# Layer norm, K and V as one pipeline over 16 token blocks, and the group term by four 32-row matmuls

**Profile.** The page is one execution under the profiler, slowest core; times in us unless marked ns, Lnnn a source line. Parts: engine busy times, 40 slices in busy tenths (PEclk is TensorE's granted clock), DMA queues, the critical chain, the costliest instruction groups (busy, mean ns, idle before and its releaser), DMA issues.

```text
span 2893.6 us, 32507 instructions; the slowest of 8 cores (2861.6 to 2893.6 us)
## 1 busy us (share of the span) xinstructions
PE 2589.9 (90%) x13228; PEld 1241.1 (43%) x13228; DVE 791.6 (27%) x1181; ACT 370.2 (13%) x490; POOL 79.5 (3%) x154
## 2 busy tenths in 40 slices
PE   2336778888987999999999999999999999999999
PEld 1222335556455344444444444444444444444444
DVE  3432223444346102301401420230141042123013
ACT  2430004445032000000000000000000000000000
POOL 0000000000000000000000000000000000000000
PEclk9998889999997799999999999999999999999999
DMA  4321111112623433444344334334334333443425
GB/s 130 91 59 22 23 22 31 30 23 49 140 68 53 79 68 69 73 75 73 60 79 75 68 70 80 71 66 82 73 61 78 73 70 69 75 77 60 80 44 149
DMA packets 36787, 198.22 MB, mean 69 GB/s; under 512 B 4770, under 2 KB 5026, under 8 KB 20450
## 3 DMA queue, kind: packets, MB, share of 16 engines
q0 software_dynamic: 21424, 159.66, 30.5%
q1 hardware_dynamic: 15218, 36.48, 4.1%
HBM read 347.38 MB, written 8.39 MB: 123 GB/s over the span
## 4 chain that ended last, share of the span: by engine, by line
PE 84%; DVE 7%; issue 3%; ACT 3%; DMA 1%; DVEq 0%; SPq 0%; ACTq 0%
PE PS L662 43%; PE PS L680 21%; PE PS L438 4%; PE PS L471 4%; PE PS L567 3%; PE PS L641 2%; PE PS L423 2%; PE PS L509 1%; PE PS L497 1%; ACT AR L1009 1%; DMA AR<-x_perm 1%; DVE AR L969 1%; DVE AR L779 1%; DVE AR L771 1%; ACT AR L1018 1%
## 5 line engine op out<-in xcount | busy, mean ns | idle before, releaser
L662 PE MATMUL PS<-AR 128*128 128x512 bf16 x5632 | 1245.3, 385 | 13.1 <-DVE AR L969 13.1
L662 PEld LDWEIGHTS PS<-AR 128*128 128x128 bf16 x5632 | 557.4, 99 | 701.5 <-issue 86.9
L680 PE MATMUL PS<-AR 128*128 128x512 bf16 x2816 | 628.6, 379 | 3.5 <-DVE AR L982 3.5
L982 DVE TENSOR_TENSOR AR<-PS,AR 128x1024 bf16<-128x1024 f32 x88 | 107.8, 1225 | 1155.6 <-ACT AR L1101 1155.6
L680 PEld LDWEIGHTS PS<-AR 128*128 128x128 bf16 x2816 | 266.3, 98 | 357.4 <-issue 51.7
L1101 ACT ACTIVATE AR<-PS 128x1024 bf16<-128x1024 f32 x88 | 90.0, 1023 | 1755.0 <-PE PS L662 1755.0
L994 DVE SCALAR_TENSOR_TENSOR AR<-PS,AR 128x512 f32<-128x512 f32 x256 | 192.2, 751 | 356.5 <-PE PS L680 356.5
L423 PE MATMUL PS<-AR 128*128 128x128 f32 x256 | 62.1, 423 | 151.9 <-DVE AR L727 134.1
L1036 ACT ACTIVATE AR<-PS,AR 128x896 bf16<-128x896 f32 (+7 forms) x196 | 148.9, 784 | 263.5 <-PE PS L497 256.5
L969 DVE TENSOR_TENSOR AR<-PS,AR 128x1024 bf16<-128x1024 f32 x128 | 154.9, 1216 | 2.3 <-PE PS L641 1.4
L438 PE MATMUL PS<-AR 128*128 128x512 bf16 x512 | 127.8, 416 | 22.9 <-DVE AR L744 17.9
(11 more groups left out here) (99 smaller groups left out, 811.3 us busy)
## 6 DMA issues: line engine op xcount, KB each, us to landing
AR<-wgu POOLq DMA_DIRECT2D x88, 1024.0 KB, 8.6
AR<-wdn POOLq DMA_DIRECT2D x32, 1408.0 KB, 11.3
AR<-x_perm SPq DMA_DIRECT2D x32, 512.0 KB, 4.2
AR<-Wq POOLq DMA_DIRECT2D x16, 512.0 KB, 5.2
AR<-Wo POOLq DMA_DIRECT2D x4, 2048.0 KB, 18.8
AR<-x_perm SPq DMA_DIRECT2D x32, 256.0 KB, 3.2
out<-AR SPq DMA_DIRECT2D x32, 256.0 KB, 2.7
AR<-Wk POOLq DMA_DIRECT2D x4, 512.0 KB, 7.3
```

The source lines that it names most:

```text
L662: ins = nc.tensor.matmul(ps[:, tc * 512:(tc + 1) * 512], GU[n % 3][:, w, hh, :], XG[:, hh * 1024 + tc * 512: hh * 1024 + tc * 512 + 512], ...
L680: ins = nc.tensor.matmul(BANK[4 + k % 4], APR[:, it * 1024 + tt * 128: it * 1024 + tt * 128 + 128], DN[m % 2][:, it, :], start=(it == 0), ...
```

**Old kernel.**

- time, median of 3 runs: 2913.7 us (2875.85 to 3173.16)
- the profiled execution: time, span of its slowest core: 2895.16 us, 2893.6 us
- busy over the span: TensorE, VectorE, ScalarE: 90%, 27%, 13%
- 0 to 200 us, slices of 40 us: TensorE busy: 3.9, 13.1, 14.1, 11.6, 13.6 us
- 214 to 414 us: TensorE, VectorE, ScalarE busy; granted TensorE clock: 146.4, 48.1, 9.1 us; 0.82 of full
- DMA share of 16 engines, 0 to 40 us and 40 to 80 us: 0.64, 0.29
- granted TensorE clock, mean of the core: 0.965

**Computes.**

```python
# x: (4, 2048, 2048) f32; 16 heads of 128, 4 K/V heads
h = layernorm(x)
q, k, v = rope(h @ Wq), rope(h @ Wk), h @ Wv
scores = q @ k.T / sqrt(128) + alibi          # causal
x = x + (softmax(scores) @ v) @ Wo
h2 = layernorm(x)
w_e = top-8 of softmax(h2 @ gate_w.T)         # 64 experts = 8 groups of 8
flat = w_e[:, inv_map]
soft = softmax(where(flat == 0, -1e9, flat), -1)          # (N, 8, 8)
xg = h2[:, None, :] + einsum("ngi,ghi->ngh", soft, mask_up_w)  # the group term
a = silu(xg_g @ gate_g.T) * (xg_g @ up_g.T)               # for each group g
x = x + sum over g of flat.sum(-1)[:, g] * (a_g @ down_g.T)
```

**Change tried.** The stage up to Q becomes one loop of 21 steps: in step s TensorE transposes block s in bf16, does V of block s - 3 (weights moving, 512 wide, so that V comes out token-major and is only copied), the rotation of K unit s - 5 and the 16 matmuls of K unit s - 4 (a 512-token chunk of one K head). Each x block is one DMA of 2,048 features; the statistics are `bn_stats` on VectorE, the normalisation is one ScalarE activation to bf16, and ScalarE also evicts the transposes and V. All weights of K and V are loaded at the start, ahead of the constants and the rotary tables. The group term takes 32 mask rows (four groups) at a time, replicated on four quarters of the partitions, and does two feature slices by four matmuls of 32 rows into four banks; it runs after every fourth down tile, and each pair waits for both adds of the pair before.

```diff
+        for tt in range(16):
+            if tt >= 4:
+                sy.wait_ge(x_normed, tt - 3)
+            sy.dma_start(out=XL[tt % 4], in_=x_r[tt]).then_inc(x_ld[tt % 4], 16)
+            if tt == 1:
+                for dst, src in CONSTS:
+                    sy.dma_start(out=dst, in_=src).then_inc(const_ld, 16)
+            if tt == 3:
+                sy.dma_start(out=COS2K, in_=dr["COS2_K"]).then_inc(tab_ld, 16)
+                sy.dma_start(out=SIN2K, in_=dr["SIN2_K"]).then_inc(tab_ld, 16)
...
+        for k in range(2):
+            gp.dma_start(out=WV[k], in_=dr["Wv"][k]).then_inc(wv_ld, 16)
+        for kv in range(4):
+            gp.dma_start(out=WK[:, kv, :, :], in_=dr["Wk"][kv]).then_inc(wk_ld, 16)
         gp.dma_start(out=INVF[0:1, 0:64], in_=dr["inv_flat"]).then_inc(inv_ld, 16)
-        for n in range(8):
-            if n >= 2:
-                gp.wait_ge(kv_mm, n - 1)
-            src = dr["Wk"][n] if n < 4 else dr["Wv"][n - 4]
-            gp.dma_start(out=WKV[n % 2].rearrange("p (hh q) -> p hh q", q=128),
-                         in_=src).then_inc(wkv_ld[n % 2], 16)
-        gp.wait_ge(x_tposed, 32)
+        gp.wait_ge(v_mm, 16)
...
+        def x_transpose(tt):
+            te.wait_ge(x_normed, tt + 1)
+            for half in range(2):
+                n = 2 * tt + half
                 if n >= 2:
                     te.wait_ge(xln_done, n - 1)
                 for j in range(8):
-                    ins = nc.tensor.transpose(PS[2 + hc][:, j * 128:(j + 1) * 128],
-                                              XLNORMP[tt % 2][:, j * 128:(j + 1) * 128], IDNF)
+                    hh = 8 * half + j
+                    ins = nc.tensor.transpose(XBANK[half][:, j * 128:(j + 1) * 128],
+                                              XN[tt % 2][:, hh * 128:(hh + 1) * 128], IDNB)
                 ins.then_inc(x_tposed, 1)
...
+        def v_tile(tt):
+            te.wait_ge(xln_done, 2 * tt + 2)
+            if tt == 0:
+                te.wait_ge(wv_ld, 32)
+            if tt >= 2:
+                te.wait_ge(v_done, tt - 1)
+            for hh in range(16):
+                ins = nc.tensor.matmul(BANK[2 + tt % 2], XLN[:, hh * 2048 + tt * 128:hh * 2048 + tt * 128 + 128],
+                                       WV[hh // 8][:, hh % 8, :], start=(hh == 0), stop=(hh == 15))
+            ins.then_inc(v_mm, 1)
+
+        def k_unit(u):
+            c, kv = u // 4, u % 4
+            if u == 0:
+                te.wait_ge(wk_ld, 64)
+            if u >= 2:
+                te.wait_ge(k_raw, u - 1)
+            te.wait_ge(xln_done, 8 * c + 8)
+            for hh in range(16):
+                ins = nc.tensor.matmul(BANK[4 + u % 2], WK[:, kv, hh, :],
+                                       XLN[:, hh * 2048 + c * 512:hh * 2048 + c * 512 + 512],
+                                       start=(hh == 0), stop=(hh == 15))
+            ins.then_inc(k_mm, 1)
+
+        def k_rotate(u):
+            te.wait_ge(k_raw, u + 1)
+            if u >= 2:
+                te.wait_ge(k_sin, u - 1)
+            nc.tensor.matmul(BANK[6 + u % 2], JROT, RAW[:, (u % 2) * 512:(u % 2) * 512 + 512],
+                             start=True, stop=True).then_inc(k_rot, 1)
+
+        for s in range(21):
+            if s < 16:
+                x_transpose(s)
+            if 3 <= s < 19:
+                v_tile(s - 3)
+            if 5 <= s:
+                k_rotate(s - 5)
+            if 4 <= s < 20:
+                k_unit(s - 4)
+        te.wait_ge(k_sin, 16)
...
+        def xg_pair(g, p):
+
+            n = g * 8 + p
+            if p == 0:
                 te.wait_ge(softg_done, g + 1)
-                if g == 0:
-                    te.wait_ge(muta_ld, 16)
-            if n >= 2:
-                te.wait_ge(xg_done, n - 1)
-            psX = SETA[hh % 2]
-            for tc in range(2):
-                ins = nc.tensor.matmul(psX[:, tc * 512:(tc + 1) * 512],
-                                       MUTA[0:64, hh * 128:(hh + 1) * 128],
-                                       SOFTG[0:64, tc * 512:(tc + 1) * 512], start=True, stop=True)
+                if g % 4 == 0:
+                    te.wait_ge(muta_ld, 64 * (g // 4 + 1))
+            if n >= 1:
+                te.wait_ge(xg_done, 2 * n)
+            for r in range(4):
+                hh, tc = 2 * p + r // 2, r % 2
+                ins = nc.tensor.matmul(BANK[r], MUTA[32 * r:32 * r + 32, hh * 128:(hh + 1) * 128],
+                                       SOFTG[32 * r:32 * r + 32, tc * 512:(tc + 1) * 512], start=True, stop=True)
             ins.then_inc(xg_mm, 1)
...
-                    if g + 1 < G and k % 2 == 1:
-                        xg_tile(g + 1, k // 2)
+                    if g + 1 < G and k % 4 == 3:
+                        xg_pair(g + 1, k // 4)
...
+        def x_stats(tt):
+            ve.wait_ge(x_ld[tt % 4], 16 * (tt // 4 + 1))
+            if tt >= 8:
+                ve.wait_ge(x_mv, tt - 7)
+            for k in range(4):
+                ve.bn_stats(out=BST[:, 24 * (tt % 8) + 6 * k:24 * (tt % 8) + 6 * k + 6],
+                            in_=XL[tt % 4][:, 512 * k:512 * k + 512]).then_inc(x_stat, 1)
...
+        def k_rope_first(u):
+            c = u // 4
+            raw = RAW[:, (u % 2) * 512:(u % 2) * 512 + 512]
+            ve.wait_ge(k_mm, u + 1)
+            if u >= 2:
+                ve.wait_ge(k_rot, u - 1)
+                ve.wait_ge(k_cos, u - 1)
+            ve.tensor_copy(out=raw, in_=BANK[4 + u % 2]).then_inc(k_raw, 1)
+            ve.wait_ge(k_raw, u + 1)
+            if u >= 1:
+                ve.wait_ge(k_done, u)
+            ve.tensor_tensor(out=QCOS, in0=raw, in1=COS2K[:, c * 512:c * 512 + 512],
+                             op=ALU.mult).then_inc(k_cos, 1)
+
+        def k_rope_second(u):
+            c, kv = u // 4, u % 4
+            ve.wait_ge(k_rot, u + 1)
+            ve.tensor_tensor(out=QSIN, in0=BANK[6 + u % 2], in1=SIN2K[:, c * 512:c * 512 + 512],
+                             op=ALU.mult).then_inc(k_sin, 1)
+            ve.wait_ge(k_cos, u + 1)
+            ve.wait_ge(k_sin, u + 1)
+            ve.tensor_tensor(out=KT[:, kv * 2048 + c * 512:kv * 2048 + c * 512 + 512], in0=QCOS, in1=QSIN,
+                             op=ALU.add).then_inc(k_done, 1)
+
+        x_stats(0)
+        x_nmr(0)
+        x_stats(1)
+        x_nmr(1)
+        x_stats(2)
+        for s in range(21):
+            if s + 2 < 16:
+                x_nmr(s + 2)
+            if s == 5:
+                ve.wait_ge(tab_ld, 32)
+            if s >= 5:
+                k_rope_first(s - 5)
+            if s + 3 < 16:
+                x_stats(s + 3)
+            if s >= 5:
+                k_rope_second(s - 5)
+        ve.wait_ge(v_done, 16)
         ve.wait_ge(v_ones, 1)
         ve.tensor_scalar(out=VA[:, 8, :, :], in0=VA[:, 8, :, :], scalar1=OTH0, scalar2=None,
...
-                             in1=den.unsqueeze(2).to_broadcast([128, 8, 8]), op=ALU.mult).then_inc(soft_done, 1)
+            if tt >= 1:
+                ve.wait_ge(soft_tposed, tt)
+            for u in range(2):
+                ve.tensor_tensor(
+                    out=SOFT4[:, 128 * u:128 * u + 128].rearrange("p (c g s) -> p c g s", c=4, s=8),
+                    in0=N2[:, 32 * u:32 * u + 32].rearrange("p (g s) -> p g s", s=8).unsqueeze(1).to_broadcast([128, 4, 4, 8]),
+                    in1=den[:, 4 * u:4 * u + 4].unsqueeze(1).unsqueeze(3).to_broadcast([128, 4, 4, 8]),
+                    op=ALU.mult).then_inc(soft_done, 1)
...
+        def x_normalise(tt):
+            se.wait_ge(ln_nmr, tt + 1)
+            if tt >= 2:
+                se.wait_ge(x_tposed, 2 * tt - 2)
+            se.activation(XN[tt % 2], XL[tt % 4], AF.Identity, bias=nmr1(tt),
+                          scale=rstd1(tt)).then_inc(x_normed, 1)
+
+        def xln_evict(tt):
+            for half in range(2):
+                se.wait_ge(x_tposed, 2 * tt + half + 1)
+                se.copy(out=XLN3[:, half * 8:half * 8 + 8, tt * 128:(tt + 1) * 128],
+                        in_=XBANK[half].rearrange("p (a b) -> p a b", b=128)).then_inc(xln_done, 1)
+
+        def v_evict(tt):
+            se.wait_ge(v_mm, tt + 1)
+            se.copy(out=VA[:, tt, :, 0:128],
+                    in_=BANK[2 + tt % 2].rearrange("p (kv f) -> p kv f", f=128)).then_inc(v_done, 1)
+
+        x_rstd(0)
+        x_normalise(0)
+        x_rstd(1)
+        for s in range(19):
+            if s + 2 < 16:
+                x_rstd(s + 2)
+            if s + 1 < 16:
+                x_normalise(s + 1)
+            if s < 16:
+                xln_evict(s)
+            if s >= 3:
+                v_evict(s - 3)
```

More of the change, by code:

```diff
@@ L202, in build @@
     VA = bfv(163840, 16 * 4 * 130).rearrange("p (tt kv f) -> p tt kv f", kv=4, f=130)
[L203 to L207, removed]
+    XL = [f32v(98304 + 8192 * k, 2048) for k in range(4)]
+    XN = [bfv(131072 + 4096 * k, 2048) for k in range(2)]
+    WV = [bfv(139264, 8 * 512).rearrange("p (hh f) -> p hh f", f=512),
```

(183 more changed lines are left out.)

112 lines of the change are left out of this document (18 added, 94 removed).

**Predicted.** The prediction took neither half ahead of Q to be bound by work, and TensorE to set the merged step. 2894 - 209 - 25 = 2660 us, plus 15 for clock and waits, gave 2675 us, range 2625 to 2745.

**Effect.** The edit saved 8.5% of the run time.

The changed kernel took 2736.52 us, the median of 4 runs (2627.45 to 3103.45), against 2894.77 us of the kernel before (2872.57 to 3173.16). In two of the four runs one die ran at a lower clock than the other, which lifts the median; the ratio without such runs is 0.9153, 95% interval 0.9129 to 0.9178. The lowest times are 2627.45 us and 2872.57 us, about 245 us apart. The profiled execution took 2627.45 us; its slowest core is core 7.

What follows compares the result with a forecast made beforehand.

Steps and rivals of the forecast that it cites:

- about 209 us: Ahead of the first Q matmul: Q would start at about 205 instead of 414 us, 209 us gained.
- one merged step of transposes, V and K: Ahead of Q: layer norm, V and K laid over one another, TensorE setting about 9 us a step.
- The case that the prediction feared: Ahead of Q: in-order engines wait within each step, 21 steps of 20 us, time 2890 us; within 2%: chance 0.03.
- The step was put at 9 us: Ahead of Q, TensorE per step: 7.1 us of matmuls, 1.6 of bf16 transposes, 0.2 of rotation.
- the 145 forecast: Ahead of Q, once K units flow: sixteen steps would take 145 us.
- Start-up was put at 60 us: Start of the kernel: loading x, the weights and the tables would take 60 us before K units flow.
- that loss at 13 us: Group term: if the four 32-row matmuls did not run together, the new term would lose 13 us.
- the 31 forecast: Seven overlapped groups: 39 us gained by concurrent matmuls, less 1.2 us a group for a second add.
- The loss ahead of the first gate matmul: Group 0, not overlapped: waiting for both adds of a pair would lose some 5 us.
- 25 were forecast: Group term: net gain of 25 us after the added waits and group 0's loss.
- 2675: Whole kernel: the forecast time in us, with a range of 2625 to 2745.
- 15 us were added for a lower clock and waits within steps: Whole kernel: 15 us added to the sum of 2660 us.

**Why the prediction was nearly right, and for which reasons it was not.**

The main cause of the gain is that the stage ahead of Q no longer waits within itself. The first Q matmul moved from 414.1 to 194.7 us, 219 us earlier, and the time fell by about 245 us (2872.57 to 2627.45 us, the lowest of each; ratio 0.9153). About 24 us are the group term: with the old group term put back alone the kernel took 2651.73 us.

- **Right: where the time lay.** The prediction said that neither the layer norm nor K and V were bound by work, and that about 209 us could go there. 219 us went.

- **Wrong in the main reason: laying layer norm, V and K over one another.** The prediction saw that each half waited within itself, but derived the whole 209 us from one merged step of transposes, V and K. With the new code but these three stages one after another on every engine, Q started at 234.2 us and the kernel took 2673.74 us. So merging them is worth 39.5 us of the 219 on top of the rest. With, in addition, one block of the layer norm at a time, Q started at 308.2 us: there the overlap between blocks inside the layer norm is worth 74 us. How these 113.5 us split depends on the order in which the two overlaps are taken out; blocks one by one within the merged step was not run. The remaining 106 us (414.1 to 308.2) are there without either: the layer norm's end moved by 24 us (214.0 to 190.0), and K and V shrank by 82 us (200.1 to 118.2). The step that failed is this attribution: the sum of the merged step was right about the end, and 180 of the 219 us are there already when each stage, still by itself, stops waiting within itself and does somewhat lighter work. That the sum came out is in part luck, as its terms below show.

- **What one block of the layer norm cost before.** The chain of waits of the kernel before, 0 to 480 us, is a ring with one block in flight (start us, length us, what; L1009 are ScalarE's sums, L727 VectorE's normalisation, L423 the transposes, L1018 the evictions):

```profile
191.30 1.16 ACT AR L1009 x2
192.54 1.16 ACT AR L1009 x2
...
195.97 0.82 DVE AR L727
197.04 1.95 PE PS L423 x8
199.07 1.02 ACT AR L1018
200.15 1.96 PE PS L423 x8
...
203.09 1.16 ACT AR L1009 x2
```

 ScalarE's sums of the next block stand behind the evictions of this one in its program, and the second half can be normalised only when the first half's transposes have read the one buffer that both use: 203.09 - 191.30 = 11.8 us a block. (The chain puts the eviction at 199.07 ahead of the second transposes; by the code they wait for the second normalisation, which ran beside it from 199.1 to 199.9 us.) In the new code, block by block, it is 9.85 us; with blocks overlapped 4.33 us, in which ScalarE is busy 19.6 of 20 us. In the full pipeline it hides behind TensorE's 8.0 us.

- **What K and V lost.** Before, the eight pieces of 64 matmuls took 14.99 to 16.92 us each, 127.7 us in all. Between and behind them lay 72.5 us without any of these matmuls: 35.8 after the K pieces for the rotation, 36.7 after the V pieces for copies and f32 transposes. With the new code, stages in order and blocks one by one, the same 512 matmuls took 55.7 us for V and 16 x 3.45 = 55.2 us for K, and everything between them 7 us. So 65 of the 82 us are those gaps and 17 us are matmuls that ran faster. The granted clock was 0.82 in that stretch before, and 1.00 from 120 to 220 us where only the stages were in order. That coming without gaps raised the clock fits, but no run changed the gaps alone.

- **Right: TensorE sets the step.** With every transpose done four times a step grew from 8.0 to 10.7 us and Q started 33.9 us later. The case that the prediction feared, in which TensorE, VectorE and ScalarE wait for each other and a step takes their sum of 20 us, did not come. The step was put at 9 us and measured 8.0: 16 bf16 transposes took 0.89 us where 1.6 had been estimated, and 32 matmuls 6.9 us where it said 7.1. The steps at the end, without transposes, took 7.1 us. So the way from the first K unit to Q took 120.7 us, 24 less than the 145 forecast. Start-up was put at 60 us before K units flow and took 74.0 us, which took 14 of these back: two errors of opposite sign.

- **The group term: right size, with one term missed.** It said that a group's term would fall from 8.6 to 3 us if four 32-row matmuls run together; they took 0.33 us a pair, 2.6 us a group. With all four on the same 32 rows a pair took 0.96 us and the kernel 2676.92 us, 49 us more, and 25 more than with the old group term put back: without their concurrency the new group term would have lost time, as the prediction said, which put that loss at 13 us. A group fell from 240.49 to 235.04 us where the gate matmuls took 152.12 us in both, 38 us over seven groups, better than the 31 forecast: the second add at the end of a group cost the 1.2 us it was put at (3.3 instead of 2.1 us), but the term itself was 2.6 instead of 3 us, and the down tiles, interrupted half as often, took 9.60 us for 44 matmuls instead of two times 4.85. The loss ahead of the first gate matmul was 10 to 11 us, not 5: 5 in group 0's own term, and about 5 more in the router, which now makes and transposes four copies of the softmax weights in another order; the prediction left that out. With the old group term put back the kernel took 2651.73 us, so the net is 24 us where 25 were forecast. The Trainium skill, "TensorE: Matmul & The Clock Gate", Part 3, Packing small matmuls, says that matmuls on distinct 32-row groups run concurrently and gives 3.07 times for four of 32 rows and 512 columns; this case's trace agrees, with 0.96 / 0.33 = 2.9 times.

- **Why 2675 was still some 48 us above the profiled execution (2627.45 us).** 15 us were added for a lower clock and waits within steps, and neither came: no idle time is listed ahead of the V and K matmuls, and the granted clock from 100 to 160 us was 1.00. 10 us more were gained ahead of Q than forecast. And the sum started from the slowest core of one profiled execution, 2893.6 us, while the lowest time of the kernel before is 2872.57 us, 21 us less: on that core the first group's 704 gate and up matmuls took 170.49 us, against 154.42 us on another core. That core-to-core difference is not part of the change.

**What to carry to other kernels.**

When a stage shows low busy time on every engine, read the ring that repeats in the chain of waits: the period of one block (11.8 us here) against the busiest engine's work for it (VectorE, 67.8 us busy from 40 to 200 us, or about 5.0 us a block) says what double buffers and another order inside the stage can give, before any two stages are merged. Here that alone, with somewhat lighter work, brought a block to 4.33 us. Once TensorE has no gap left, work added to it counts in full, and an operation to shrink is one with rows of the array to spare: here matmuls of 32 rows on four quarters cost 0.33 us for four, where four on the same rows cost 0.96. Check what the new layout costs where nothing overlaps it (10 us here), and take the base from several cores before adding terms of 15 us to it.

**What was not expected of the hardware.**

The granted clock after a sparse stretch. While the group term of group 0 is made, which nothing overlaps, TensorE did only its 32 matmuls in 21 us, and the granted clock was 0.50 (1.2 GHz). The gate matmuls that follow are dense on every core, but the clock came back differently. The kernel before, core 5 and then core 2 (stretch, length, busy us and instructions of TensorE, its weight loads, VectorE, ScalarE and GpSimd, granted clock, DMA share, GB/s):

```profile
928.00:949.00 21.00, 15.98 (x32) 2.28 (x32) 18.87 (x16) 0.00 (x0) 0.32 (x1) 0.50 1.02 162
949.00:1000.00 51.00, 50.88 (x188) 20.86 (x189) 2.45 (x2) 3.33 (x3) 1.06 (x2) 0.79 0.34 63
1000.00:1050.00 50.00, 50.00 (x197) 20.91 (x195) 3.67 (x3) 3.07 (x3) 1.58 (x3) 0.83 0.35 64
1050.00:1119.00 69.00, 69.00 (x322) 31.25 (x321) 6.51 (x6) 5.12 (x5) 2.64 (x5) 1.00 0.41 77
```

```profile
943.00:1000.00 57.00, 56.70 (x253) 25.23 (x254) 3.83 (x4) 4.35 (x4) 1.58 (x3) 0.96 0.34 62
1000.00:1050.00 50.00, 50.00 (x233) 22.70 (x232) 5.29 (x5) 4.09 (x4) 2.11 (x4) 1.00 0.47 85
```

Core 5 stayed near 0.8 for 100 us and lost 16 us (170.49 against 154.42 us for the first group's 704 gate and up matmuls); core 2 was at 0.96 at once. Cores 4 and 7, on the die of core 5, took 170.56 and 161.84 us, cores 1 and 3, on the die of core 2, 154.66 and 154.63 us. The same happened on core 7 of the changed kernel with every transpose done four times (172.07 us) and on core 7 with the three stages in order and one block of the layer norm at a time (171.87 us), and not in the changed kernel itself (153.57 to 154.75 us on the six cores with all of these matmuls on record). What decides it stays open.

The granted clock did not tell the speed of transposes in the layer norm. With layer norm, V and K one after another 16 bf16 transposes took 1.94 us, with TensorE busy 8.6 of 20 us, and 0.89 us in the dense pipeline; the granted clock is listed as 1.00 in both stretches. The f32 transposes of the kernel before show the same two prices, 1.95 and 1.08 us for eight. So where TensorE is sparse, the duration of a row says more than the clock beside it.
